# Two graph layers: another order for the first panel, the bias additions and the factors

### Which function is being tuned?

```python
x = x + gat0(layernorm(x), adj)              # h + softmax(mask(leaky(s1_i + s2_j))) @ node
x = x + layernorm(x) @ Wf.T + bf
x = x + gat1(layernorm(x), adj)              # softmax(mask(leaky(f1_i + f2_j))) @ (h @ W)
x = x + moe(layernorm(x), top 2 of 8 experts)
```

### What does the change do?

TensorE's first panel gets a loop of its own: for each chunk it takes all four blocks with m1 and V[0], then all four with m2 and V[1], and it waits for each half by itself. VectorE makes the low part of V[1] of the first chunk behind that chunk's m1. In the second layer GpSimd's bias additions wait, from the second chunk on, until the last sums are finished. The exponentials of the column factors wait for their own argument alone, and VectorE makes the factors before the other two arguments; the exponentials of the row factors wait for those.

```diff
                     for c in range(PANELS):
 
                         pool.wait_ge(turned_done, step[0, c] + 1)
+                        if c == 1:
+
+                            pool.wait_ge(before.summed_used, PANELS + 1)
                         if c == PANELS - 1:
                             pool.wait_ge(stats_read, 1)
                         nc.gpsimd.tensor_tensor(tiles(c), tiles(c), bias_row.rearrange("p (o f) -> p o f", o=1)
...
                     settle(act, 0, 3)
                 else:
                     exp_table()
-                act.wait_ge(args_ready, 1)
+                act.wait_ge(arg2_ready, 1)
                 nc.scalar.activation(BD[:, 0, :], warg[:, 2, :], ACT.Exp).then_inc(exps_ready, 1)
                 nc.scalar.activation(BD[:, 1, :], warg[:, 2, :], ACT.Exp, scale=alpha).then_inc(exps_ready, 1)
                 act.wait_ge(row0_done, 1)
...
                 nc.vector.tensor_reduce(smax[:, 1:2], PS[:, 0, 0:P], AX.X, ALU.max).then_inc(allmax, 1)
                 dve.wait_ge(neg_ready, 1)
                 dve.wait_ge(allmax, 1)
-                nc.vector.tensor_scalar(warg[:, 2, :], S12[:, 1, :], smax[:, 1:2], None, ALU.subtract)
+                nc.vector.tensor_scalar(warg[:, 2, :], S12[:, 1, :], smax[:, 1:2], None, ALU.subtract)\
+                    .then_inc(arg2_ready, 1)
                 nc.vector.tensor_scalar(warg[:, 0, :], S12[:, 0, :], smax[:, 1:2], 1.0 - alpha,
                                         ALU.add, ALU.mult).then_inc(warg0, 1)
+                if layer == 0:
+                    add(PANELS - 1)
+
+                    dve.wait_ge(kept, 16 * 2)
+
+                for m in range(2):
+                    dve.wait_ge(exps_ready, m + 1)
+                    if layer == 1:
+                        nc.vector.scalar_tensor_tensor(VF[:, m], BD[:, m], V_SCALE * LOW, rstd[:], ALU.mult, ALU.mult)\
+                            .then_inc(factors_ready, 1)
+                    else:
+                        nc.vector.tensor_scalar(BD[:, m], BD[:, m], V_SCALE * LOW, None, ALU.mult)\
+                            .then_inc(factors_ready, 1)
+
                 dve.wait_ge(warg0, 1)
                 nc.vector.tensor_scalar(warg[:, 1, :], warg[:, 0, :], -1.0, 0.0, ALU.mult, ALU.min).then_inc(warg0, 1)
                 dve.wait_ge(warg0, 2)
                 nc.vector.tensor_scalar(warg[:, 0, :], warg[:, 0, :], 0.0, None, ALU.min).then_inc(args_ready, 1)
-                if layer == 0:
-                    add(PANELS - 1)
-
-                    dve.wait_ge(kept, 16 * 2)
-
-                dve.wait_ge(exps_ready, 2)
-                if layer == 1:
-
-                    nc.vector.scalar_tensor_tensor(VF, BD[:], V_SCALE * LOW, rstd[:].rearrange("p (o t) -> p o t", o=1)
-                                                   .to_broadcast((P, 2, TILES)), ALU.mult, ALU.mult)\
-                        .then_inc(factors_ready, 1)
-                else:
-                    nc.vector.tensor_scalar(BD[:], BD[:], V_SCALE * LOW, None, ALU.mult).then_inc(factors_ready, 1)
-                dve.wait_ge(factors_ready, 1)
-
-
-            return Node(warg, s1_T, exps_ready, s1T_in)
+                dve.wait_ge(factors_ready, 2)
+
+
+            return Node(warg, s1_T, args_ready, exps_ready, s1T_in)
 
         def attention_stage(layer, node):
 
...
                     nc.vector.tensor_tensor(product[c % 2][m], val1[:, SUB * c:SUB * c + SUB, :], factor, ALU.mult)\
                         .then_inc(product_ready, 1)
 
-            def low_part(dve, c):
-
-                for m in range(2):
+            def low_part(dve, c, parts=range(2)):
+
+                for m in parts:
                     dve.wait_ge(v_high, 2 * c + 1 + m)
                     nc.vector.scalar_tensor_tensor(V[m][:, SUB * c:SUB * c + SUB, F + 1:VCOLS],
                                                    V[m][:, SUB * c:SUB * c + SUB, 0:F + 1], -LOW, product[c % 2][m],
...
                                             ALU.bitwise_and).then_inc(m1_ready, 1)
                     if first and j == 0:
 
+                        low_part(dve, 0, (1,))
                         dve.wait_ge(m1_ready, 1)
                         nc.vector.tensor_tensor(m2, adj_w, m1, ALU.bitwise_xor).then_inc(masks_ready, 1)
                     if first and j + 1 < PANELS:
...
                 products(dve, 0)
                 dve.wait_ge(row_loaded, 16)
                 gate(0, 0, (0, 1)).then_inc(gates, 1)
-                low_part(dve, 0)
+                low_part(dve, 0, (0,))
                 panel(dve, 0, True, False)
                 over(dve, 1, PANELS - 1, lambda w: panel(dve, w, False, False))
                 panel(dve, PANELS - 1, False, True)
...
             @block.tensor
             def _(pe):
                 pe.sem_inc(masks_used, 2)
+                def first_panel():
+
+                    for j in range(PANELS):
+                        for m in range(2):
+                            pe.wait_ge(v_low, 2 * j + 1 + m)
+                            pe.wait_ge((m1_ready, masks_ready)[m], j + 1)
+                            for ib in range(SUB):
+                                if j == 0 and m == 0:
+                                    pe.wait_ge(acc_out, ib + 1)
+                                lhs = ring[j % 2][m].bitcast(F8).rearrange("p (i s) -> p s i", s=SUB)
+                                for s in range(SUB):
+                                    last = nc.tensor.matmul(acc(ib, m), lhs[:, s, ib * P:ib * P + P],
+                                                            V[m][:, SUB * j + s, :], start=(j == 0 and s == 0),
+                                                            stop=(j == PANELS - 1 and s == SUB - 1))
+                                if m == 1 and j == PANELS - 1 and ib < SUB - 1:
+                                    last.then_inc(acc_done, 1)
+                        last.then_inc(masks_used, 1)
+
                 def pe_panel(w):
                     for j in range(PANELS):
 
...
                                                     stop=False)
                     return last
 
-                over(pe, 0, PANELS, pe_panel)
+                first_panel()
+                over(pe, 1, PANELS, pe_panel)
                 if layer == 1:
                     experts.tensor(pe)
 
...
             def _(act):
                 high_parts(act, 0)
                 act_gate(0, 0, (3,)).then_inc(gates_last, 1)
+                act.wait_ge(node.args_ready, 1)
                 nc.scalar.activation(AC[:], node.warg[:, 0:2, :], ACT.Exp).then_inc(node.exps_ready, 1)
                 nc.scalar.copy(node.s1_T[0:TILES, :], PS[0:TILES, 6, 0:P]).then_inc(node.s1T_in, 1)
                 act.wait_ge(node.s1T_in, 1)
```

More of the change, by code:

```diff
@@ L105 @@
     s1_T: object
+    args_ready: object
     exps_ready: object
@@ L733, in node_stage @@
             warg0 = node_sem(L + "warg0")
-            args_ready = node_sem(L + "args_ready")
+            args_ready = sem(L + "args_ready")
+            arg2_ready = node_sem(L + "arg2_ready")
             exps_ready = sem(L + "exps_ready")
```

### What did one profiled run look like?

One profiled execution on the slowest core, in us unless ns is written; L12 is line 12 of the kernel. 1 busy time (PEld: TensorE's weight loads), 2 busy tenths in 40 slices (PEclk: granted clock), 3 DMA queues, 4 the chain that ended last, 5 costly groups with the idle time before them and its releaser, 6 DMA issues.

```text
span 688.2 us, 17177 instructions
## 1 busy us (share of the span) xinstructions
PE 615.7 (89%) x5932; PEld 529.7 (77%) x5932; DVE 567.1 (82%) x1441; ACT 463.6 (67%) x738; POOL 291.5 (42%) x411
## 2 busy tenths in 40 slices
PE   3648899999999999795999999999999989999980
PEld 2637788888888888694788888888888877778860
DVE  5899988998988987899988878797989887657493
ACT  2979878777786884359876665756667456655641
POOL 3721344343443410220031136455474527777772
PEclk9969999999999999998999999999999999999995
DMA  9976777989989810000060041003100226351445
GB/s 165 102 78 60 78 64 77 102 77 92 76 80 96 75 22 0 0 2 18 1 79 17 1 118 52 21 28 93 33 24 9 63 67 152 107 136 60 146 146 167
DMA packets 48946, 47.87 MB, mean 70 GB/s; under 512 B 7493, under 2 KB 42133, under 8 KB 48885
## 3 DMA queue, kind: packets, MB, share of 16 engines
q0 software_dynamic: 22464, 25.08, 32.3%
q1 hardware_dynamic: 25078, 20.18, 12.3%
q10 hardware_dynamic: 1344, 1.84, 1.0%
HBM read 84.74 MB, written 12.66 MB: 142 GB/s over the span
## 4 chain that ended last, share of the span: by engine, by line
PE 65%; DVE 9%; POOL 8%; issue 7%; DMA 5%; ACT 4%; SPq 1%; POOLq 0%; DVEq 0%; ACTq 0%
PE PS L1394 57%; POOL ys L1741 7%; PE PS L1799 2%; DMA raw<-in_adj 2%; PE PS L870 2%; PE PS L1825 1%; ACT work L272 1%; DVE work L1217 1%; DVE V L1224 1%; DMA X<-in_x 1%; DVE work L1252 1%; PE PS L1421 1%; DVE X L982 1%; DVE turned L237 1%; DVE work L264 1%
## 5 line engine op out<-in xcount | busy, mean ns | idle before, releaser
L1394 PE MATMUL PS<-V,work 128*128 128x258 f16 x4048 | 456.6, 274 | 22.9 <-DVE work L1257 13.2
L1394 PEld LDWEIGHTS PS<-V,work 128*128 128x128 fp8e4 x4048 | 393.2, 98 | 84.4 <-issue 30.3
L272 ACT ACTIVATE work<-s_row,s_big 128x512 uint8<-128x512 f32 (+1 forms) x270 | 213.3, 861 | 75.0 <-DVE work L1252 65.6
L264 DVE TENSOR_SCALAR work<-s_row,neg_s 128x512 uint8<-128x512 f32 (+1 forms) x242 | 139.2, 576 | 0.0
L1252 DVE TENSOR_TENSOR work<-mask,work 128x512 uint32<-128x512 uint32 x128 | 88.4, 691 | 52.2 <-PE PS L1394 38.5
L228 POOL DMA_DIRECT2D raw<-in_adj x128 | 70.9, 559 | 108.2 <-DVE turned L237 88.6
L1274 DVE TENSOR_TENSOR work<-mask,work 128x512 uint32<-128x512 uint32 x126 | 91.5, 726 | 0.1
L1595 POOL TENSOR_TENSOR work<-work 128x258 f32<-128x258 f32 x56 | 45.6, 825 | 71.3 <-ACT work L1439 67.9
L602 POOL DMA_INDIRECT xs<-mask x56 | 61.3, 1095 | 29.1 <-issue 15.2
L1439 ACT ACTIVATE work<-PS,AC 128x258 f32<-128x258 f32 x128 | 52.0, 474 | 25.6 <-PE PS L1394 21.7
L246 ACT ACTIVATE mask<-turned 128x2048 uint16 (+2 forms) x36 | 61.6, 1713 | 9.8 <-DVE turned L237 9.8
(11 more groups left out here) (228 smaller groups left out, 572.8 us busy)
## 6 DMA issues: line engine op xcount, KB each, us to landing
raw<-in_adj POOLq DMA_DIRECT2D x128, 128.0 KB, 6.3
mask<-xs SPq DMA_DIRECT2D x70, 64.5 KB, 1.9
s_row<-s_rows SPq DMA_DIRECT2D x14, 256.0 KB, 3.7
V<-ys SPq DMA_DIRECT2D x7, 512.0 KB, 5.7
X<-in_x SPq DMA_DIRECT2D x8, 256.0 KB, 5.0
mask<-in_L_ffn_W SPq DMA_DIRECT2D x2, 1024.0 KB
out_x<-X ACTq DMA_DIRECT2D x28, 64.0 KB
xs<-raw SPq DMA_DIRECT2D x2, 516.0 KB
```

The lines of the kernel that those rows point to most:

```text
L264: last = nc.vector.tensor_scalar(gate8[j % 2][:, :, s], s1_row[:, w % 2, :], neg_s2[:, SUB * j + s:SUB * j + s + 1], float(ONE_BYTE), ALU. ...
L272: last = nc.scalar.activation(gate8[j % 2][:, :, s], s1_row[:, w % 2, :], ACT.Relu, scale=BIG, bias=s2_big[:, SUB * j + s:SUB * j + s + 1])
L1394: last = nc.tensor.matmul(acc(ib, m), lhs[:, s, ib * P:ib * P + P], V[m][:, SUB * j + s, :], start=(j == 0 and s == 0), stop=(j == PANELS ...
```

### How long did it take before?

| What | us |
|---|---|
| the profiled execution, its own time; its span | 689.89; 688.2 |
| TensorE busy; VectorE busy | 615.7; 567.1 |
| last sums of one block, alone: L1196, L1199, L1203 | 0.43, 0.29, 0.35 |
| L982, four blocks, without and with GpSimd's L816 beside it | 1.12; 1.11 |
| 32 matmuls of L1394 at full clock; 8 of L1421 | 3.68; 0.92 |
| distance of the starts of two chunks in the second layer's first panel | 4.03 |
| the wait for raw (from adj) ahead of the first layer's third panel, from 91.47 | 7.53 |
| TensorE, 36 to 78 us: granted clock (share of full) | 0.84 |
| TensorE, 352 to 600 us: granted clock (share of full) | 1.00 |

### Did it help?

Change in run time: -0.49%.

The kernel takes 686.14 us (median of five runs, 685.47 to 687.70) against 690.12 us before (five runs); the ratio is 0.9951, interval [0.9939, 0.9964]. The profiled execution took 685.47 us, the fastest of the five.

What follows compares the result with a forecast made beforehand. TensorE was taken to bound most of the run, with other engines setting three stretches around the second layer's start. Terms 2.2 + 0.4 + 0.3 + 1.2 = 4.1 us gave 685.6 us, range 684.2 to 687.6 us.

Steps and rivals of the forecast that it cites:

- Bias additions: Last sums before the second layer: additions held back from the second chunk on free VectorE about 2.2 us.
- Factors first: Before the second layer's first products: moving both orders behind the exponentials' argument counts 0.4 us, against VectorE's 0.35 us stand.
- Order of TensorE: Second layer's first panel: tail shrinks by up to half a chunk, 1.84 us; about 1.2 us remain after ScalarE's drains.
- First layer: Factors first in the first layer: 0.3 us, as VectorE's chain runs on through ScalarE, GpSimd and the mask load.
- The way to the other side: Second layer's first panel: pauses hold TensorE's lower clock, seven chunks take 7.36 us each, about 709 us; slower: 0.03.

### Why was the prediction right, and where it was not?

**The main cause.** The main gain is that GpSimd no longer adds the bias beside VectorE's last sums of the first layer: a new wait holds its additions back, from the second chunk on, until these sums are done. In the traces the stretch from the first of these sums to the next additions shrank from 8.04 us to 5.87 us. With this wait put alone into the kernel before, the time fell to 687.35 us, ratio 0.9969 [0.9957, 0.9981], and the stretch to the same 5.87 us; with it taken out of the changed kernel the time was 689.2 us, ratio 0.9990 [0.9981, 0.9999], and the stretch 8.05 us.

**Bias additions: forecast 2.2 us, measured 2.17 us.** The forecast took the three VectorE instructions that stood beside a bias addition and their lengths alone, and it argued that the additions would do no harm later, next to additions that read PSUM. Both held: beside GpSimd's additions, VectorE's addition of products (one input in PSUM) takes 1.12 us for four, as alone, and the sums with both inputs in SBUF took 0.5 to 0.9 us longer. The Trainium skill, "SBUF — State Buffer", section "Who interferes with whom", says that a VectorE instruction with two SBUF inputs contends with a GpSimd instruction that reads SBUF, and one with at most one SBUF input does not, outside of certain modes. The trace agrees in both directions: 0.5 to 0.9 us longer with two SBUF inputs, 1.12 us for four either way with one input in PSUM.

**Factors first: forecast 0.4 us in the second layer, measured 0.44 us.** VectorE now makes the factors of the values ahead of two other arguments. From the first addition of products to the first products of values it is 25.28 us with the old order of the factors and 24.83 to 24.85 us in all four executions with the new one, with and without the bias wait. No run changed the factors alone.

**Order of TensorE: forecast 1.2 us, measured 0.2 to 0.5 us.** This is the term that was mis-sized. In the first panel TensorE now takes all blocks with the first mask, then all with the second. The forecast held that its tail shrinks by up to half a chunk, 1.84 us, and that about 1.2 us of it remain, the rest being lost in the wait for the second block's drain (ScalarE's copy of the block's sums out of PSUM). It did not work out the 1.2 us. The tail did shrink: counted from the first products, TensorE came to the second panel at 36.03 us, against 37.54 us before. But then it stood 0.96 us for that drain, and the second block began at 38.04 us, against 38.42 us before.

The forecast took the drains as a fixed hold of the second block alone. They are the end of a chain of ScalarE, which starts at VectorE's last low part and goes through four gates, the first block's drains, two gates and the other drains. For TensorE that chain had waited only 0.31 us, and the second block's drains came 0.22 us earlier than before. The other 0.16 us of the second block's gain is slack: before, it began 1.13 us after the start of its drains, now 0.97 us after it. In the changed kernel's profiled execution a further 0.2 us was lost ahead of the fourth block, whose drains waited 0.38 us for GpSimd.

From the first products to the end of the second panel, the new order took 65.53 us, and 65.32 us in the kernel without the bias wait. The kernel before took 65.73 us there, and the changed kernel with only TensorE's old order put back 65.83 us. With ScalarE's two gates put behind the drains the changed kernel took 65.02 us, and the third block's drains then waited 1.15 us for GpSimd: two limits stand behind each other there.

**First layer: forecast 0.3 us, not to be seen in the time.** The forecast let the earlier factors run on through ScalarE, GpSimd and the mask load. The first products did come 0.26 us earlier after the maximum that they start from (3.00 against 3.26 us), but the mask load was issued only 0.05 to 0.09 us earlier after it (50.95 to 50.98 against 51.03 and 51.04 us). The third panel waits for the landing of that load, and the time from its issue to VectorE's transposition of what it brought was 8.47, 8.72 and 9.20 us in three executions of the same first-layer code, and 9.33 and 9.00 us in two with the old one. That the profiled execution of the changed kernel had its last sums 0.96 us earlier than before is within the 1.47 us by which that start varied with the same code, and no run shows it as a gain of the change.

**The clock.** The way to the other side, that the pauses within the chunks hold TensorE's clock at its lower level, did not come: from the second chunk of the second layer's first panel on the granted clock was 1.00, as it was before. Only the first chunk ran in part at the lower level (0.59, and 0.70 before).

**The sum.** From before to after, the stretches of the traces shrank by 2.17 + 0.43 + 0.20 = 2.8 us; the forecast was 4.1 us and the medians differ by 3.98 us. So the time met the forecast closer than the terms did, and as far as the runs show that is luck. The interval of the ratio, 0.9939 to 0.9964, is 2.5 to 4.2 us and holds 2.8 us. The other 1.2 us are not shown to come from the change: the start of the last sums varied by 1.47 us between executions of the same code, and the stretch behind the second panel lay between 307.41 and 308.16 us in all six, with the changed kernel's profiled execution the shortest.

### What carries over to other kernels?

When GpSimd's work has slack, look for VectorE instructions of one kind that differ in length: here those with two SBUF inputs beside a GpSimd addition took 0.5 to 0.9 us longer, and a wait that moved GpSimd's work next to instructions with a PSUM input cost nothing (1.12 us for four either way). When an engine is to finish a stage earlier, price what the next stage waits for by the engine that frees it: how much of that engine's row is idle time that can go, and how long behind its work the stage began before. Here the drains had waited 0.31 us, the second block had 0.16 us of slack, and of the 1.5 us by which TensorE came early 0.2 to 0.4 us remained against the kernel before.

### What did the runs show that was not expected?

The executions vary more ahead of and behind the changed stages than the smaller terms are worth: 1.47 us in the start of the last sums with the same code. In those two executions 1.19 us of it is there at the first layer's first products already (41.66 and 42.85 us); the rest arises behind them. The stretches from the last sums to the first products agree to 0.02 us between executions of the same code (5.87 us in four, 24.83 to 24.85 us in four), so a term of 0.4 us can be read from them where the medians of five runs cannot tell it. The stretch behind the first products does not agree so well: with the same code it was 65.53 and 65.32 us, as GpSimd held the fourth block's drains in one execution and not in the other.
